# Performer attention: query maxima in three bf16 parts, diagonal terms in row groups

## The edit

1. `qd` loses its three diagonal products and with them its wait for `q2`.
2. `q_max` becomes one reduction of all 1056 numbers into a new float32 tile `mr`. The banks are released when it ends. A new step `q_split` on DVE follows: it writes the maximum as three bf16 parts (high, mid, low) with four operations on 24 numbers a partition, each behind the one before. It is this step that waits for the earlier chunk's `mt`.
3. `mt` turns the three parts by three bf16 products with a bf16 identity in place of three float32 transposes. `Mt` is bf16.
4. `qft` takes the diagonal terms off by four new float32 products (weights: a third table `less` in `kon`, -1/8 per channel; `qsq` streams), and the three parts by four bf16 products with `pick`.
5. `q2` is queued aside, and on POOL it waits for the earlier chunk's `qft` and no longer for its `qd`. PE waits for it in `qft`.
6. `kf` computes its diagonal terms by twelve products in row groups, each with a 32x128 weight and 2 columns into its own bank, in place of three with 128x128 and 8 columns.
7. Two casts at the start fill `identh` and `pick`; the second waits for the `kon` load, and PE waits for both. Four costs of the planner are new.

```diff
@@ -1312,7 +1312,9 @@
     sincos = ph.sb("sincos", [128, 2, L])
-    kon = ph.sb("kon", [128, 2, 88])
+    kon = ph.sb("kon", [128, 3, 88])
+    identh = ph.sb("identh", [128, 128], BF16)
+    pick = ph.sb("pick", [128, 88], BF16)
     d2 = ph.sb("d2", [128, 8])
@@ -1343,15 +1345,16 @@
     t3 = ph.sb("t3", [128, 2, CH])
-    Mz = ph.sb("Mz", [128, 2, 3, 128])
-    Mt = ph.sb("Mt", [128, 2, CH])
+    Mz = ph.sb("Mz", [128, 2, 3, 128], BF16)
+    Mt = ph.sb("Mt", [128, 2, CH], BF16)
+    mr = ph.sb("mr", [128, 2, 4, 6])
     qsq = ph.sb("qsq", [128, 2, CH])
...
 
-    mask, sel = kon[:, 0, :], kon[:, 1, :]
+    mask, sel, less = (kon[:, k, :] for k in range(3))
     turn, turn0, mean0 = hm[:, 0, :], hm[:, 1, :], hm[:, 2, :]
@@ -1389,7 +1392,7 @@
             "ctx_mask": ("DVE", .9), "ctx_turn": ("PE", .25), "ctx_out": ("ACT", .38),
-            "qd": ("PE", 1.5), "q_max": ("DVE", 1.75), "mt": ("PE", .4), "mt_out": ("ACT", .49), "qft": ("PE", 1.5),
+            "qd": ("PE", .85), "q_max": ("DVE", 1.3), "q_split": ("DVE", .8), "mt": ("PE", .3), "mt_out": ("ACT", .49), "qft": ("PE", 1.5),
             "q_exp": ("ACT", 1.45), "den": ("PE", .7), "num": ("PE", .7), "inv": ("ACT", 1.15), "o": ("DVE", .61),
@@ -1683,12 +1686,12 @@
         yield from until("q_sum", n, c)
-        put("q2", n, c)
-        yield
+        aside("q2", n, c)
         yield from take_four("qd", n, c)
...
         give_four(("qd", (n, c)), "q_max", n, c)
+        put("q_split", n, c)
         yield
@@ -1845,7 +1848,11 @@
     def diag(kind, *key):
-        return half(kind, *key)[:, 0, 264:288]
+        return half(kind, *key)[:, :, 264:270]
+
+    def split(c, part):
+
+        return Mz[:, c % 2, :, :].rearrange("p t (i k) -> p t i k", i=4)[:, :, :, 2 * part:2 * part + 2]
 
@@ -1911,7 +1918,7 @@
             pe.wait_ge(S("load"), 32)
-            pe.wait_ge(S("made"), 5)
+            pe.wait_ge(S("made"), 7)
             for kind, key in ph.order:
@@ -1993,7 +2000,10 @@
                     for t in range(3):
-                        m = mm(diag(kind, n, c)[:, 8 * t:8 * t + 8], t2[:, c % 2, t * 128:(t + 1) * 128], d2[:, :])
+                        for i in range(4):
+                            r = slice(32 * i, 32 * i + 32)
+                            m = mm(diag(kind, n, c)[:, i, 2 * t:2 * t + 2], t2[r, c % 2, t * 128:(t + 1) * 128],
+                                   d2[r, 2 * i:2 * i + 2])
                     m.then_inc(S(kind), 1)
@@ -2046,17 +2056,14 @@
                             r = slice(32 * i, 32 * i + 32)
-                            mm(p[:, i, t * 88:(t + 1) * 88], Q[r, n % 2, ts(c, t)], wsl(n, 1536, 88)[r, :])
-                    pe.wait_ge(S("q2"), upto("q2", n, c))
-                    for t in range(3):
-                        m = mm(diag(kind, n, c)[:, 8 * t:8 * t + 8], qsq[:, c % 2, t * 128:(t + 1) * 128], d2[:, :])
+                            m = mm(p[:, i, t * 88:(t + 1) * 88], Q[r, n % 2, ts(c, t)], wsl(n, 1536, 88)[r, :])
                     m.then_inc(S(kind), 1)
...
                     p = wait_bank(kind, key)
-                    pe.wait_ge(S("q_max"), upto("q_max", n, c))
+                    pe.wait_ge(S("q_split"), upto("q_split", n, c))
                     for t in range(3):
-                        m = pe.transpose(p[:, t * 128:(t + 1) * 128], Mz[:, c % 2, t, :], ident)
+                        m = mm(p[:, t * 128:(t + 1) * 128], Mz[:, c % 2, t, :], identh[:, :])
                     m.then_inc(S(kind), 1)
@@ -2067,9 +2074,12 @@
                         mm(p[0:88, i, 0:CH], wsl(n, 1536, 88)[r, :], Q[r, n % 2, cs(c)], True, False)
+                    pe.wait_ge(S("q2"), upto("q2", n, c))
+                    for i, r in enumerate(rows):
+                        mm(p[0:88, i, 0:CH], less[r, :], qsq[r, c % 2, :], False, False)
                     pe.wait_ge(S("mt_out"), upto("mt_out", n, c))
                     for i, r in enumerate(rows):
-                        m = mm(p[0:88, i, 0:CH], sel[r, :], Mt[r, c % 2, :], False, True)
+                        m = mm(p[0:88, i, 0:CH], pick[r, :], Mt[r, c % 2, :], False, True)
                     m.then_inc(S(kind), 1)
@@ -2126,7 +2136,10 @@
             v.memset(eps[:, 1, :], 18 * EPS).then_inc(S("made"), 1)
-            v.wait_ge(S("made"), 5)
+            v.tensor_copy(identh[:, :], ident).then_inc(S("made"), 1)
+            v.wait_ge(S("later"), 32)
+            v.tensor_copy(pick[:, :], sel).then_inc(S("made"), 1)
+            v.wait_ge(S("made"), 7)
             v.wait_ge(S("load"), 32)
@@ -2247,17 +2260,22 @@
                     n, c = key
-                    prev = earlier(n, c)
                     v.wait_ge(S("qd"), upto("qd", n, c))
-                    if prev:
-                        v.wait_ge(S("mt"), upto("mt", *prev))
-                    for t in range(3):
-                        v.tensor_reduce(Mz[:, c % 2, t, :].rearrange("p (i k) -> p i k", i=4)[:, :, 0:2],
-                                        heads("qd", n, c)[:, :, 2 * t:2 * t + 2, :], AX.X, ALU.max).then_inc(S("q_most"), 1)
-                    most = Mz[:, c % 2, :, :].rearrange("p t (i k) -> p t i k", i=4)[:, :, :, 0:2]
-                    v.wait_ge(S("q_most"), 3 * upto(kind, n, c))
-                    v.tensor_tensor(most, most, diag("qd", n, c).rearrange("p (t i h) -> p t i h", t=3, i=4),
-                                    ALU.add).then_inc(S(kind), 1)
+                    v.tensor_reduce(mr[:, c % 2, :, :], heads("qd", n, c), AX.X, ALU.max).then_inc(S(kind), 1)
+                elif kind == "q_split":
+                    n, c = key
+                    k = upto(kind, n, c)
+                    most = mr[:, c % 2, :, :].rearrange("p i (t h) -> p t i h", h=2)
+                    high, mid, low = (split(c, part) for part in range(3))
+                    v.wait_ge(S("q_max"), upto("q_max", n, c))
+                    if earlier(n, c):
+                        v.wait_ge(S("mt"), upto("mt", *earlier(n, c)))
+                    v.tensor_copy(high, most).then_inc(S("q_high"), 1)
+                    v.wait_ge(S("q_high"), k)
+                    v.tensor_tensor(mid, most, high, ALU.subtract).then_inc(S("q_rest"), 1)
+                    v.tensor_tensor(most, most, high, ALU.subtract).then_inc(S("q_rest"), 1)
+                    v.wait_ge(S("q_rest"), 2 * k)
+                    v.tensor_tensor(low, most, mid, ALU.subtract).then_inc(S(kind), 1)
                 elif kind == "o":
@@ -2333,14 +2351,14 @@
                     n, c = key
-                    d24 = dg[:, c % 2, :].rearrange("p (i t h) -> p i t h", i=4, t=3)
+                    d24 = dg[:, c % 2, :].rearrange("p (i g) -> p i g", i=4)
                     s.wait_ge(S("kf"), upto("kf", n, c))
...
                         s.wait_ge(S("kf_less"), upto("kf_less", *earlier(n, c)))
-                    s.activation(d24, diag("kf", n, c).rearrange("p (t i h) -> p i t h", t=3, i=4), ACT.Copy).then_inc(S("kf_diag"), 1)
+                    s.activation(d24, diag("kf", n, c), ACT.Copy).then_inc(S("kf_diag"), 1)
                     s.activation(KF[:, c, :, :, :], heads("kf", n, c), ACT.Copy).then_inc(S(kind), 1)
@@ -2458,7 +2476,7 @@
                     if prev:
-                        g.wait_ge(S("qd"), upto("qd", *prev))
+                        g.wait_ge(S("qft"), upto("qft", *prev))
                     else:
@@ -3478,8 +3496,8 @@
     pair = (row // 16 == np.arange(88)[None] // 44).astype(f)
-    pick = (row == np.arange(88)[None] // 44).astype(f)
-    a["c_kon"] = asc(np.stack([pair, -pick], axis=1))
+    pick = (row % 2 == np.arange(88)[None] // 44).astype(f) * (row < 6)
+    a["c_kon"] = asc(np.stack([pair, -pick, f(-0.125) * pair], axis=1))
     a["c_d2"] = asc((np.arange(128)[:, None] // 16 == np.arange(8)[None]) * f(0.125))
```

## The program it belongs to

```
def softmax_kernel(data, proj, is_query, eps=0.0001):
    dn = data.shape[-1] ** (-0.25)
    ratio = proj.shape[0] ** (-0.5)
    dd = jnp.einsum('bhnd,md->bhnm', data * dn, proj)
    diag = jnp.sum(data * data, axis=-1, keepdims=True) * 0.5 * (dn * dn)
    if is_query:
        mx = jnp.max(dd, axis=-1, keepdims=True)
    else:
        mx = jnp.max(dd, axis=(-1, -2), keepdims=True)
    return ratio * (jnp.exp(dd - diag - mx) + eps)
```

## Where the time went without the edit

| | us |
|---|---|
| runs, median of 3 | 11120.06 |
| runs, lowest and highest | 11108.48 and 11123.93 |
| span of the profiled execution, first to last instruction | 11102.5 |
| of it layers a and b, to about | 5340 |
| of it layer c (the Performer), to about | 9380 |
| of it layers d, e and f, the rest | 1722.5 |

### Its profile

One profiled execution on the slowest core, in us unless ns is written; L12 is line 12 of the kernel. 1 busy time (PEld: TensorE's weight loads), 2 busy tenths in 40 slices (PEclk: granted clock), 3 DMA queues, 4 the chain that ended last, 5 costly groups with the idle time before them and its releaser, 6 DMA issues. The chain is left out here.

```text
span 11102.5 us, 159680 instructions
## 1 busy us (share of the span) xinstructions
PE 9398.8 (85%) x56794; PEld 4972.7 (45%) x56794; DVE 7584.7 (68%) x8585; ACT 6067.6 (55%) x12476; POOL 5542.6 (50%) x3721
## 2 busy tenths in 40 slices
PE   7888888888888775776899899999899998799897
PEld 3333333343333333666555555555555554433334
DVE  5999999999999995666666555555555553344633
ACT  4666666667666663111466666656666665233233
POOL 5888888989888885666333232222223320011010
PEclk8999999999999998887999999989999998899988
DMA  2222222222222223666100000000000001200003
GB/s 71 75 79 77 79 78 79 77 79 82 76 81 78 78 78 112 195 201 188 59 1 4 1 4 1 4 1 4 4 1 4 1 10 41 93 1 1 1 1 140
DMA packets 259082, 623.27 MB, mean 56 GB/s; under 512 B 26280, under 2 KB 114448, under 8 KB 255993
## 3 DMA queue, kind: packets, MB, share of 16 engines
q1 hardware_dynamic: 203672, 438.27, 11.9%
q0 software_dynamic: 51840, 169.91, 5.1%
q10 hardware_dynamic: 2784, 4.87, 0.1%
HBM read 572.05 MB, written 40.90 MB: 55 GB/s over the span
## 5 line engine op out<-in xcount | busy, mean ns | idle before, releaser
L978 POOL TENSOR_TENSOR a_dBu<-a_du,a_Bs 128x960 f32<-128x960 f32 (+1 forms) x1280 | 2716.1, 2145 | 221.2 <-DVE a_H L750 201.1
L750 DVE TENSOR_TENSOR_SCAN a_H<-a_pA,a_dBu 128x962 f32<-128x962 f32 (+1 forms) x1280 | 2655.7, 2075 | 109.6 <-ACT a_pA L919 56.0
L919 ACT ACTIVATE a_pA<-a_delta,a_al 128x480 f32<-128x480 f32 (+1 forms) x2560 | 1624.8, 639 | 1148.7 <-DVE a_H L750 1144.1
L541 PE MATMUL a_pY<-a_H,cst 128*128 128x480 f32 (+1 forms) x5120 | 2212.3, 554 | 34.5 <-ACT a_Y L936 34.2
L758 DVE TENSOR_TENSOR a_H<-a_H,a_pC 128x960 f32<-128x960 f32 (+1 forms) x1280 | 1397.0, 1091 | 84.9 <-PE a_pC L541 83.7
L541 PEld LDWEIGHTS a_pY<-a_H,cst 128*128 128x128 f32 x5120 | 975.3, 193 | 706.0 <-issue 539.5
L541 PE MATMUL a_pC<-a_stk,a_sel 96*128 96x480 bf16 (+1 forms) x1280 | 471.2, 368 | 514.3 <-DVE a_H L758 506.1
L3380 POOL TENSOR_TENSOR e_P<-e_P 128x1024 f32<-128x1024 f32 (+1 forms) x80 | 151.8, 1919 | 1464.8 <-ACT e_P L3356 1464.8
L2441 POOL TENSOR_TENSOR c_KF<-c_KF,c_dg 128x1056 f32<-128x1056 f32 x192 | 385.4, 2007 | 872.7 <-DVE c_MX L2206 872.1
L1089 POOL DMA_INDIRECT b_gath<-b_tab,b_idx x648 | 615.4, 950 | 395.4 <-issue 176.6
L2279 DVE SCALAR_TENSOR_TENSOR X<-c_P,c_be,X 128x384 f32<-128x384 f32 x192 | 118.2, 616 | 919.8 <-PE c_P L1902 919.8
(11 more groups left out here) (463 smaller groups left out, 18332.6 us busy)
## 6 DMA issues: line engine op xcount, KB each, us to landing
a_Bs<-a_brows SPq DMA_DIRECT2D x512, 480.0 KB
a_Bs<-a_brows SPq DMA_DIRECT2D x128, 384.0 KB
d_W<-in_d_w SPq DMA_DIRECT2D x32, 1024.0 KB, 7.7
f_W<-in_f_w SPq DMA_DIRECT2D x32, 1024.0 KB, 7.7
b_tab<-b_TT SPq DMA_DIRECT2D x32, 576.0 KB
b_gath<-b_tab,b_idx POOLq DMA_INDIRECT x648
a_zt<-a_sz SPq DMA_DIRECT2D x36, 256.0 KB
a_sz<-a_zt SPq DMA_DIRECT2D x16, 480.0 KB
```

What stands on the lines that cost most here:

```text
L541: return pe.matmul(out, lhsT, rhs, start=start, stop=stop, skip_group_check=True)
L750: v.tensor_tensor_scan(span(H[:, g % NH, :], g), factors(g), span(dBu[:, g % ND, :], g), 0.0, ALU.mult, ALU.add).then_inc(S(kind), 1)
L919: s.activation(pA[:, k, at:at + z], delta[:, u % 2, h, 0:z], ACT.Exp, scale=al[:, o + 2 * d, h, n:n + 1]).then_inc(S(kind), 1)
L978: g.tensor_tensor(inner(dBu[:, i % ND, :], i), du[:, u % 2, :, 0:z], Bs[:, p % NB, i % 2, 0:z].unsqueeze(1).broadcast_to([128, 2, z]), ALU ...
```

## A guess before measuring

Layer c was taken as bound by PE's own work in a fixed order. PE -161 and waits -13 gave -174, at 0.91 -158, with the start -152: 10968 us from 11120.06, range 10888 to 11085.

## Timing with the edit

Run time went down by 1.5%.

The changed kernel's median is 10942.99 us (10925.42 to 10953.31, 4 runs) against 11120.0 (11108.48 to 11123.93, 4 runs): ratio 0.9848, 95% interval [0.9837, 0.9859], 177 us less. The profiled executions have spans of 11102.5 and 10951.5, 151 us apart, where the forecast was 152. The two differences part because a profiled execution is one of the runs: the changed one took 10953.31 by the runs' clock, only 1.8 us over its span, and was the slowest of its four. So 1.8 us lies around a span, not the 17.6 that I read from the median before. The execution profiled before was then a quick one: its 11102.5 and 1.8 make 11104.3, less than its quickest run of the four.

The account below looks back on a forecast made before the run.

Parts of the forecast that it names:

- The sum of PE's work: Layer c on PE: product changes sum to -0.79 us a chunk over 192 chunks, -161 us at clock 0.94.
- A microsecond taken from PE should come off the end nearly whole: Layer c: PE's own work bounds it, so 0.91 of the -174 us was let through, -158.
- 40 us either way: All steps of layer c: the planner's new costs reorder them, unpriced by any row, given 40 us either side.
- DVE's load "nothing": DVE in layer c: load grows about 115 us against some 1800 us idle, costing nothing.
- The slower rival: `q_split` on DVE becomes PE's wait; at 1.1 us more a chunk the time is 11179 us; chance 0.07.
- The first rival: Layer c: other engines, ACT and DVE, take a third or more back; 11070 if 100 us return; chance 0.20.
- The clock's: PE in layer c: mean granted clock rises from 0.94 to 0.96, another 74 us off, 10894; chance 0.12.
- The products not cheaper: PE's new products all at their upper ends: only -45 us on PE, about 11080 in total; chance 0.06.
- POOL's wait at 0: `q2` on POOL now waits for the earlier chunk's `qft`; this was costed at 0.
- the start at 6 us: Layer's start: PE's first product must wait for the `kon` load and a cast, +6 us once.
- up to 12 us: If PE ran late, each of POOL's `q2` waits would hold PE's `kf` by up to 12 us.
- The waits: PE's waits on the query maximum: -20 us before ordinary products, +7 before the transposes, together -13 us.

Follow-up runs that it names:

- e4: Changed kernel's operations in the exact step order of the kernel before, by set planner costs; layer c 3953.2 us, ratio to before 0.9954.
- e9: Operations of the kernel before in the changed kernel's step order; layer c 4026.4 us, ratio to before 1.0027.
- e7: Changed kernel with four copies of 24 numbers behind the split of the maximum, on a tile nobody reads; layer c 3913.1 us, ratio to before 0.9916.
- e3: Changed kernel with four more dependent copies of 24 numbers ahead of the split of the maximum; layer c 3935.9 us, ratio to before 0.9946.
- e6: Changed kernel with the queries' squares in four buffers in place of two; layer c 3858.8 us, ratio to before 0.9869.
- e5: Changed kernel with the second cast, and PE's wait for it, moved later; layer c 3848.2 us, ratio to before 0.9853.
- e8: Changed kernel with four extra copies ahead of the split and its planner cost raised from 0.8 to 1.65; layer c 3935.4 us, ratio to before 0.9943.
- e2: Changed kernel with the keys' diagonal terms as before, three whole-array products; layer c 3860.5 us, ratio to before 0.9871.

## Looking back

### Why the prediction was right, and which step was wrong

The sum of PE's work was sound. That the total came so near it is in part luck: two steps were wrong, and their errors cancelled.

- *The sum of PE's work* was right: -161 us forecast, -167.6 measured. By its terms: the queries' diagonal products were taken at 0.76 and cost 0.69 in most places (the keys' row of the same shape in the earlier trace rows); the row that I used ends at a change to column groups. `mt` came out within 0.03 and the subtraction within 0.02, the latter because `less` cost 0.10 less than `sel` and `pick` 0.08 more than said. The thin products cost 0.06 more than said, and the features ahead of them 0.11 less, which I had not in the sum: -0.69 - 0.21 + 0.17 - 0.09 = -0.82 us a chunk with the medians over the layer, 168 us at 0.94.
- *"A microsecond taken from PE should come off the end nearly whole"*, let through at 0.91, is the step that failed as a rule. It depends on the order: of 134 us by which PE's busy time fell in the old order, 50 came off (e4); of 197 in the new order, 172 (e9 to the changed kernel). In the old order PE's idle time took the rest, 469 us in place of 384.
- *"40 us either way"* for the order was mis-sized: 99 us to the good with these operations. These two errors cancelled, and that was luck: 0.91 of 174 with no order gain is 158, 50 plus 99 is 149.
- *DVE's load "nothing"* was wrong: 144 us more on it cost 59 (e7). The forecast's 115 us did not come. The operations put 72 us on DVE in the old order (e4, 2298.5 against 2226.0) and 39 in the new one. What these 39 cost was not tried.
- *The slower rival* named the right engine, but not the right wait, and its price was too high: with 0.9 us a chunk more in the chain the layer lost 82 us (e3), not 192 times 0.9 = 173. PE's waits on the split, which it named, were 21 us of that, and 3.0 in the changed kernel. At its own point, 0.8 us, it would not have turned the sign.
- *The first rival*, engines that take a third back, is what the old order shows: 85 of 134 us were taken back there. *The clock's* gain did not come: 0.94 in both. *The products not cheaper*: refuted by the rows above.
- *POOL's wait at 0* and *the start at 6 us* held (e6, e5). The "up to 12 us" of each of POOL's waits was a misreading: 12 is the mean of the ten in the earlier trace rows, the longest was 26.4.
- *The waits*, -13 us: those on the maximum fell by 40, more than said (before ordinary products 31 for 20; before the turning products 8.5 less in place of 7 more), and others rose by 51.

### What to carry to other kernels

When the order of work comes from a planner with written costs, measure a change of operations in both orders before crediting either: here 50 and 172 us. Here, cutting work on the busiest engine uncovered waits until the list was made anew with the shorter times; a list made anew for the longer split (e8) brought nothing. And an engine that was busy 59% of the time was not free: a step put into its queue was paid for in part by the steps behind it.

### What the runs showed of the hardware

- Twelve float32 products (24 instructions) of 32x128 weights and 88 columns cost PE 0.74 us when row-group products follow and 0.85 when whole-array products follow (the changed timeline, and e2). With 2 columns in place of 88, and whole-array products behind them, they still cost 0.71. The Trainium skill (TensorEngine Tiling, Key Properties) says that a change of tiling mode drains TensorE; these 0.11 us agree with it, though no run shows the drain itself. The Trainium skill's figure of 60 cycles a matmul (TensorEngine Tiling, Instruction Overhead), an estimated 0.60 us for the 24 at 2.4 GHz, lay below the 0.71 that was measured.
- The four float32 products with `sel` before and with `less` after have the same shapes, yet `sel` cost 0.75 us with whole-array work behind it and `less` 0.65 with four more products in row groups behind it: the same tenth of a microsecond.
- Four bf16 products in row groups cost 0.27 us. Half as many instructions at half the price each, as forecast, would be a quarter of the 0.75 of `sel`, 0.19. They too stand at the end of their row-group stretch, so the same tenth may be in it; that was not tried.
